# Deviations inverted tile group by tile group, constants streamed by TensorE, wide operands in routing

### Which function is being tuned?

```python
x = x + _L0_conv_ref(_ln_c(x), ...)          # attention, 12 heads, relative positions
t = _to_tokens(x)
t = t + _L0_ffn_ref(_ln_t(t), ...)           # 8 experts, the best one
x = _from_tokens(t, x)
x = x + _L1_conv_ref(_ln_c(x), ...)          # Fourier mixer
...                                          # 3 experts, one for each image
x = x + _L2_conv_ref(_ln_c(x), ...)          # attention
...                                          # 8 experts, the best two
x = x + _L3_conv_ref(_ln_c(x), ...)          # attention
...                                          # 8 experts, the best two
def _ln_t(v, eps=1e-05):
    m = jnp.mean(v, axis=-1, keepdims=True)
    s = jnp.var(v, axis=-1, keepdims=True)
    return (v - m) / jnp.sqrt(s + eps)
```

### Which lines change?

1. `norm_stats` is gone with its eight blocks. `take_stats` now works on a group of tiles: behind the `bn_stats` it waits for them and runs one `bn_aggr` for each tile, which gives `moments` (mean and variance). `invert_deviations` on GpSimd waits for the group, adds eps (`spread`) and raises to the power -1/2 for the tiles of the group alone. Groups are 8 tiles in the setup, 2 in attention, 4 in the Fourier mixer and behind the experts of layers 0 and 2, and 1 in the experts of layer 1. The six Fourier weights and the gate weights, which `norm_stats` fetched, are now fetched at the beginning of the block that uses them.
2. `stream_idle` lets TensorE multiply two constants (`ident`, stationary, and `iota`, 128 columns) into an unused place, `times` times, each of them two matmul instructions in the trace: 4 behind each of the last six steps of attention, 8 at the beginning of a routing, 24 or 44 (one or two picks) before the ranking products, 40 behind them, 12 at the end of a routing, 12 at the beginning of the experts, and 96 or 136 at the end of the experts of layers 0 and 2.
3. In routing the gate weights become the stationary operand and 392 token columns are streamed; the logits stand by expert, and four small transposes for each step bring them back by token. In the mapping `oh_tile` becomes stationary and the 128 columns of `oh_row` are streamed, and a copy and a transpose at the end turn the result. GpSimd builds one of the four `oh_tile` of a group.
4. The mixer weights of the next layer are fetched after 8 expert tiles are turned (layer 2) or after the first (layer 1). Loops of VectorE and ScalarE in routing, of VectorE in the Fourier mixer and in layer 1's experts are written out.

```diff
-    def take_stats(self, t):
-        t = bass.ds(t, 1)
-        return self.nc.vector.bn_stats(self.stats[:, t, :].squeeze(1), self.res[:, t, :].squeeze(1))
+    def take_stats(self, tiles, taken, count, s_moments):
+
+        dve = self.nc.vector
+        for t in tiles:
+            at = bass.ds(t, 1)
+            ins = dve.bn_stats(self.stats[:, at, :].squeeze(1), self.res[:, at, :].squeeze(1))
+        ins.then_inc(taken, 1)
+        dve.wait_ge(taken, count)
+        for t in tiles:
+            ins = dve.bn_aggr(self.moments[:, at, :].squeeze(1), self.stats[:, at, :].squeeze(1))
+        ins.then_inc(s_moments, 1)
+    def invert_deviations(self, first, tiles, eps, s_moments, s_spread, count):
+        pool = self.nc.gpsimd
+        pool.wait_ge(s_moments, count)
+        at = bass.ds(first, tiles)
+        pool.tensor_scalar(self.spread[:, at], self.moments[:, at, 1:2].squeeze(2), eps, None, ALU.add).then_inc(s_spread, 1)
+        pool.wait_ge(s_spread, count)
+        pool.tensor_tensor(self.rstd[:, at], self.spread[:, at], self.mhalf[:, at], ALU.pow)
...
+    m, n = scratch.shape
+    with pe.Fori(0, times // 4) as _:
+        for _ in range(4):
+            pe.matmul(scratch, chip.ident[:, 0:m], chip.iota[:, 0:n], start=True, stop=True)
 
 
...
-def norm_stats(chip, eps, loads=()):
...
-        @block.sync
-        def _(sp):
-            for dst, src, arrived in loads:
-                sp.dma_start(dst, src).then_inc(arrived, 16)
...
-            dve.tensor_tensor(chip.mean[:], even(1), odd(1), ALU.add)
...
-            dve.scalar_tensor_tensor(out=var[:], in0=dif[:], scalar=0.25, in1=var[:], op0=ALU.mult, op1=ALU.add).then_inc(s_var, 1)
-        @block.gpsimd
-        def _(pool):
-            pool.wait_ge(s_var, 1)
-            pool.tensor_tensor(chip.rstd[:], var[:], chip.mhalf[:], ALU.pow).then_inc(s_rstd, 1)
+            pool.wait_ge(zeroed, 2)
+            for k in range(PARTS):
+                chip.invert_deviations(k * TILES, TILES, MIXER_EPS, s_moments, s_spread, k + 1)
...
+            for jj in range(B):
+                chip.invert_deviations(2 * jj, 2, EXPERT_EPS, s_moments, s_spread, jj + 1)
...
+                if s >= UNITS + LAG:
+                    stream_idle(pe, chip, S[:, 0, 0:P], 4)
...
             def score(k, h):
                 pe.wait_ge(s_xTs, 2 * (k + 1))
                 pe.wait_ge(s_out, k + 1)
+                for kt in range(2):
+                    ins = pe.matmul(logits[0:experts, h, 0:PER * T], chip.wg[:, kt, 0:experts], xT[:, h, kt], start=kt == 0, stop=kt == 1)
+                ins.then_inc(s_logit, 1)
+            def by_token(k, h):
+                pe.wait_ge(s_out, k + 2)
                 for j in range(PER):
-                    for kt in range(2):
-                        ins = pe.matmul(logits[0:T, h, j * experts:(j + 1) * experts], xT[:, h, kt, j * T:(j + 1) * T],
-                                        chip.wg[:, kt, 0:experts], start=kt == 0, stop=kt == 1)
-                ins.then_inc(s_logit, 1)
+                    ins = pe.transpose(sums[:, 0, (k * PER + j) * experts:(k * PER + j + 1) * experts], lgT[:, h, j * T:(j + 1) * T],
+                                       chip.ident[0:experts, 0:experts])
+                ins.then_inc(s_by_token, 1)
+            stream_idle(pe, chip, sums[:, 1, 0:P], 8)
+            for k in range(STEPS + 2):
+                if k < STEPS:
+                    turn(k, k % 2)
+                if k == 0:
+                    pe.wait_ge(ex.gate_in, ex.gate_ready)
+                if 1 <= k <= STEPS:
+                    score(k - 1, (k - 1) % 2)
+                if k >= 2:
+                    by_token(k - 2, k % 2)
+
+            stream_idle(pe, chip, turned[:, 0, 0, 0:P], 4 * (1 + 5 * picks))
             pe.wait_ge(s_rank, 1)
...
+            stream_idle(pe, chip, turned[:, 0, 0, 0:P], 40)
+                pe.wait_ge(s_oh_pool, g + 1)
-                    ins = pe.matmul(logits[:, 0, 0:n_tiles], oh_row[:, g % 2, j], oh_tile[:, g % 2, j],
+                    ins = pe.matmul(logits[0:n_tiles, 0, 0:P], oh_tile[:, g % 2, j], oh_row[:, g % 2, j],
+            pe.wait_ge(s_codes, 1)
+            pe.transpose(logits[:, 1, 0:n_tiles], by_tile[:], chip.ident[0:n_tiles, 0:n_tiles]).then_inc(s_codes, 1)
+            stream_idle(pe, chip, turned[:, 0, 0, 0:P], 12)
+        @block.gpsimd
+        def _(pool):
+            pool.wait_ge(s_slots, 1)
...
+                for j in range(PICKS_G - POOL_J, PICKS_G):
+                    ins = pool.tensor_scalar(oh_tile[:, g % 2, j], chip.iota[0:T, 0:n_tiles], tile_of[:, n, t + j:t + j + 1],
+                                             chip.codes[:, n, t + j:t + j + 1], ALU.is_equal, ALU.mult)
+                ins.then_inc(s_oh_pool, 1)
+            for dst, src, arrived in ex.gate_loads + ex.loads:
                 sp.dma_start(dst, src).then_inc(arrived, 16)
...
             def take_logits(k, h):
                 dve.wait_ge(s_logit, k + 1)
-                dve.tensor_tensor(lg[:, bass.ds(k * PER, PER), :], logits[0:T, h, 0:PER * experts].rearrange("p (t e) -> p t e", t=PER),
-                                  chip.bs[:, 0:experts].unsqueeze(1).broadcast_to([T, PER, experts]), ALU.add).then_inc(s_out, 1)
-
+                dve.tensor_scalar(lgT[:, h], logits[0:experts, h, 0:PER * T], chip.bs[0:experts], None, ALU.add).then_inc(s_out, 1)
+            dve.wait_ge(s_by_token, STEPS)
+            scores = sums[:, 0, 0:NE].rearrange("p (t e) -> p t e", t=NT)
...
-                for j in range(PICKS_G):
+                for j in range(PICKS_G - POOL_J):
-            step(dve.tensor_copy(code[:], logits[:, 0, 0:n_tiles]))
+            dve.tensor_copy(by_tile[:], logits[0:n_tiles, 0, 0:P]).then_inc(s_codes, 1)
+            dve.wait_ge(s_codes, 2)
+            step(dve.tensor_copy(code[:], logits[:, 1, 0:n_tiles]))
...
+            if loads:
+                sp.wait_ge(s_T, 8 if xn is None else 1)
...
+                if out is None:
+                    for k in range(NT // PER):
+                        chip.invert_deviations(k * PER, PER, MIXER_EPS, s_moments, s_spread, k + 1)
...
+            stream_idle(pe, chip, scratch[:], 12)
...
+            if picks and out is None:
+                stream_idle(pe, chip, scratch[:], 56 + 40 * picks)
...
+                    chip.take_stats(range(t, t + PER), s_stats, t // PER + 1, s_moments)
...
-        norm_stats(chip, 1e-5, ex.gate_loads)
...
+        @block.sync
+        def _(sp):
+            for dst, src, arrived in weights.loads:
+                sp.dma_start(dst, src).then_inc(arrived, 16)
+        @block.gpsimd
+        def _(pool):
+            for g in range(STEPS):
+                chip.invert_deviations(g * TILES, TILES, EXPERT_EPS, s_moments, s_spread, g + 1)
```

More of the change, by code:

```diff
@@ L53 @@
 LAYERS = 4
+MIXER_EPS, EXPERT_EPS = 1e-6, 1e-5
 def tiles_bound(picks, experts):
@@ L1373, in _ @@
             norm(1)
-            with dve.Fori(0, STEPS - 2) as g:
+            for g in range(STEPS - 2):
                 shrink(g)
@@ L1403, in build @@
                     weights = FourierWeights(chip, room)
-                    norm_stats(chip, 1e-6, weights.loads)
                     fourier_mixer(chip, layer, weights)
```

139 lines of the change are left out of this document (61 added, 78 removed).

### What does the profiler show before the change?

The page is one execution under the profiler, slowest core; times in us unless marked ns, Lnnn a source line. Parts: engine busy times, 40 slices in busy tenths (PEclk is TensorE's granted clock), DMA queues, the critical chain, the costliest instruction groups (busy, mean ns, idle before and its releaser), DMA issues. The chain is left out here.

```text
span 2657.3 us, 56080 instructions
## 1 busy us (share of the span) xinstructions
PE 2277.1 (86%) x21128; PEld 1905.6 (72%) x21129; DVE 1181.8 (44%) x2642; ACT 967.0 (36%) x1610; POOL 377.3 (14%) x309
## 2 busy tenths in 40 slices
PE   5999997799395998999996799992999997789994
PEld 3767766699374995767766699991676766689994
DVE  4655553422553343655643622226465553622224
ACT  2344442244010443454542144440345453133331
POOL 2000000233000001000000034432010000034441
PEclk9799996799695998899995599995799998589997
DMA  5000005111102102000006111114000002411114
GB/s 141 2 8 8 14 2 173 38 39 36 50 0 81 39 15 62 2 8 8 15 2 187 53 39 38 40 36 122 18 8 8 8 9 50 143 33 39 38 40 125
DMA packets 67716, 118.02 MB, mean 44 GB/s; under 512 B 10482, under 2 KB 58824, under 8 KB 66272
## 3 DMA queue, kind: packets, MB, share of 16 engines
q1 hardware_dynamic: 52740, 84.96, 11.7%
q0 software_dynamic: 13920, 28.34, 3.5%
q10 hardware_dynamic: 896, 2.41, 0.3%
HBM read 72.17 MB, written 23.79 MB: 36 GB/s over the span
## 5 line engine op out<-in xcount | busy, mean ns | idle before, releaser
L1101 PE MATMUL pH_f<-xT_f,own_f 96*128 96x128 f32 (+3 forms) x4224 | 514.1, 279 | 2.0 <-DVE xT_f L1177 2.0
L1101 PEld LDWEIGHTS pH_f<-xT_f,own_f 96*128 96x128 f32 (+1 forms) x4224 | 498.9, 195 | 3.6 <-DVE xT_f L1177 3.6
L1110 PE MATMUL pY_f<-w,hT_f 128*128 (+1 forms) x2112 | 374.1, 327 | 3.0 <-DVE y_f L1188 3.0
L489 ACT ACTIVATE pt_a<-E_a 98x784 f32<-98x784 f32 x288 | 237.1, 823 | 380.9 <-PE E_a L653 380.8
L522 DVE TENSOR_REDUCE nm_a<-S_a 98x4 f32<-98x784 f32 x288 | 280.5, 974 | 195.3 <-PE S_a L641 189.9
L1110 PEld LDWEIGHTS pY_f<-w,hT_f 128*128 128x128 f32 (+1 forms) x2112 | 338.8, 186 | 4.4 <-issue 4.2
L1148 ACT ACTIVATE hT_f<-pH_f 128x384 f32<-128x384 f32 (+1 forms) x352 | 167.8, 477 | 470.1 <-PE pH_f L1101 470.1
L641 PE MATMUL S_a<-ka_a,qa_a 64*98 64x196 f32 x2304 | 275.9, 360 | 28.2 <-DVE qa_a L420 15.9
L641 PEld LDWEIGHTS S_a<-ka_a,qa_a 64*98 64x98 f32 x2304 | 176.9, 169 | 105.5 <-issue 66.8
L653 PE MATMUL E_a<-qa_a,ka_a 64*98 64x196 f32 x2304 | 242.8, 329 | 2.1 <-ACT pt_a L489 2.1
L1188 DVE TENSOR_TENSOR y_f<-pY_f,b 128x192 f32<-128x192 f32 (+1 forms) x176 | 63.0, 358 | 396.5 <-PE pY_f L1110 396.5
(11 more groups left out here) (179 smaller groups left out, 2601.0 us busy)
## 6 DMA issues: line engine op xcount, KB each, us to landing
w<-in_L_w_dram SPq DMA_DIRECT2D x6, 4608.0 KB
got_f<-expert_rows_out SPq DMA_DIRECT2D x40, 294.0 KB
ka_a<-onehot SPq DMA_DIRECT2D x6, 1568.0 KB, 10.6
ka_a<-kT_a SPq DMA_DIRECT2D x72, 98.0 KB, 2.9
expert_rows_in<-xn SPq DMA_DIRECT2D x3, 2352.0 KB
rel<-in_L_rel_dram SPq DMA_DIRECT2D x3, 1792.0 KB
w<-in_L_w_dram SPq DMA_DIRECT2D x2, 1728.0 KB
res<-in_x_dram SPq DMA_DIRECT2D x4, 588.0 KB
```

The source lines that it names most:

```text
L489: act.activation(pt[:, u % 4], E[:, :, 0:DUO], ACT.Exp).then_inc(s_exp, 1)
L1101: ins = pe.matmul(pH[:, k % 2, g, j * rows:(j + 1) * rows], own[0:kk, k % 2, kt, f:f + P], xT[0:kk, k % 2, kt], start=kt == 0, stop=kt == 1)
L1110: ins = pe.matmul(pY[:, 0:C], hT[:, k % 2, j], w2[:, bass.ds(e * (KF * C) + j * C, C)], start=j == 0, stop=j == KF - 1)
```

### How fast was the old version?

| what | value |
|---|---|
| median of 3 runs | 2665.09 us (2657.1 to 2666.94) |
| profiled execution | 2659.13 us, span of its trace 2657.3 us |
| TensorE busy / weight loads | 2277.1 us (86%) / 1905.6 us (72%) |
| VectorE, ScalarE, GpSimd busy | 1181.8, 967.0, 377.3 us |
| mean clock granted to TensorE | 0.886 of full speed |

### What did the forecast say?

TensorE sets the pace inside long stages; time is lost at seams and low-clock routings. Seams -41.8, +11.4, +6, routing -27.9 + 3, mapping -14.4, +1, first tiles -11.7 sum to -74.4: 2584.7, rounded 2585; range 2555 to 2635 (0.89).

### Faster or slower?

Change in run time: -2.4%.

The changed kernel takes 2601.05 us (median, 2594.25 to 2602.82) against 2663.07 for the kernel before: a ratio of 0.9763 with a 95% interval of 0.9738 to 0.9787. The profiled execution's span is 2600.8 us, 56.5 less than before. The forecast was 2585, or -74.4 by the profile: the side and the range were right, and some 18 us of the gain are missing.

The account below looks back on a forecast made before the run.

Parts of the forecast that it names:

- the 0.75 us of GpSimd: Seam behind attention's last pair: an addition, a hop and 0.34 us of power on GpSimd, within 2.05 us instead of 7.84.
- (0.6 + 1.1 + 0.9 = 2.6): Seams behind groups of four: VectorE, GpSimd and barrier take 2.6 us; -5.4 at layer 1's experts and at layer 3's attention.
- +1 a layer, +3: Attention: the 16 pairs of aggregates, 0.4 us each, cost 1 us a layer, 3 in all.
- +2 a layer: Attention's end: streams of 4, 0.95 us each, partly in TensorE's waits, two delaying work; 2 us a layer, 6 in all.
- that TensorE seldom waits for: Attention: the pairs load an engine TensorE seldom awaits, so +3 us in all; without that cover 6.4 a layer.
- the 1 us for a first step at 1.2 GHz: Routing loops: 1 us given back in each of three for a slow first step, +3 against -27.9.
- stays at 1.2 GHz: Rival, routing loop: clock stays low, steps of 4.7 us, loop 40 us, three times 15 us more: 2630; chance 0.15.
- 392 columns raised the clock: Argument against the low-clock routing: in layer 2's key projection a matmul of 392 columns went from 692 ns to 339 ns.
- One of the prediction's own signs of being wrong: Whole kernel: the prediction is wrong if TensorE's stream is what the next instruction waits for.
- about as long as VectorE's chains: Routing, streams before and behind the ranking (5.7 or 10.4, and 9.4 us): match VectorE's chains, so hardly cost time.
- 0.4, hidden: Mapping: GpSimd's one operation of 56 columns, priced between 0.12 and 1.3 us, takes 0.4 and is hidden.
- a price per instruction: Rival, seams and attention: each power costs 5.44 us whatever its size, queues on GpSimd; about 2725 us, slower.

Follow-up runs that it names:

- the early drain: Changed kernel with one more GpSimd drain ahead of the powers in the experts of layers 0 and 2: 2587.84 us, ratio 0.9717 to the kernel before.
- the one with fewer streams: Changed kernel without the streams in attention's last six steps and the long ones (96, 136) ending layers 0 and 2's experts: 2605.2 us, ratio 0.9806 to the kernel before.

### Why was the prediction right, and where it was not?

*Seams.* Right in kind at six of eight, each 0.3 to 1.1 us short, 3.6 in all. Behind attention the term mis-sized is the 0.75 us of GpSimd with its "0.34 us of power": GpSimd took 1.31 us (413.60 to 414.91 in layer 0), as the share of 0.17 us a column left out the 0.41 us of an instruction, and 0.71 us is what two columns take. The barrier's 0.9 us were 0.9 to 1.25. In the setup the powers lay under the wait for the weights, as forecast; its 1.1 us are mostly that wait itself, which ended 1.0 us later (21.59 for 20.58).

*The Fourier seam and the one ahead of layer 3's attention.* Here a step failed: "(0.6 + 1.1 + 0.9 = 2.6)" takes the barrier to be as dear as behind attention. Behind experts with indirect transfers it holds GpSimd's drain, 5.3 and 9.2 us, which VectorE's work on the fetched rows had hidden. That is 14.5 of the 18 us, and the early drain gave back 13.2 us of the median (12 by the ratios) and brought the kernel to 2587.84. That this is so near the 2585 forecast is partly luck: of the other stages, some gained 9.4 us more than forecast (groups at the experts' end, routing loops, mapping) and some 12 less (the other seams, attention, first tiles). The wait for the weights itself was as forecast.

*Groups at the experts' end.* +5.6 for +8.4: an item takes 2.88 us instead of 2.48, so that the aggregates cost 0.4 and the wait nothing.

*Attention.* "+1 a layer, +3" for the aggregates and "+2 a layer" for the streams were near in sum: 2.5 us measured, the aggregates 1.0 in the two twelfths and some 0.5 at the end, the streams 1.0. The step that failed is that an engine "that TensorE seldom waits for" costs no more than that: in half of the attentions with these pairs the clock fell where they stand, for 3 to 5 us, and in none of the nine without. The beginning of layer 2's attention, too, was 9.4 us longer (74.4 for 65.0). There the clock rises 22.7 us after the first product (999.14), where before it rose 8.8 after it, in the midst of the earlier trace rows, over the same instructions. This is no fixed cost of the change. In the version with all one-hots on VectorE and in the one with fewer streams the clock rose 8.8 us after the first product, and the beginning took 65.0 as before. Windows of the former, TensorE:

```profile
1007.97:1016.75 8.78, 8.78 (x28) 0.50 0.99 268
1016.75:1036.00 19.25, 18.70 (x67) 1.00 0.40 82
```

These two lost time in the eighth twelfth instead and took 390.0 and 389.1 us for the stage. In layers 0 and 3 of the changed kernel's profile the beginning was 3.2 and 5.4 us shorter than before, so that the three beginnings nearly cancel. Why the clock rises sooner or later there stays open; constants at the entry did not cure it.

*Routing.* The loop came as worked out, 2.51 us a step against 2.6, and the 1 us for a first step at 1.2 GHz was paid in layer 3 alone (1.7 us). The rival "stays at 1.2 GHz" forecast 40 us for it; 38.3 is what it takes without the constants. So the rival's mechanism was real, and what the prediction set against it, that "392 columns raised the clock", did not hold here: the streams decide. The Trainium skill's page "TensorE: Matmul & The Clock Gate", Part 4, says that transposes do not engage the full clock as other matmuls do. Turns and small transposes stand among the wide products here: the loop without constants (0.50) is in line with it, the one with them (1.00) shows that such a mixture can keep the clock once it is up.

*Ranking.* One of the prediction's own signs of being wrong came: in layers 2 and 3 TensorE's stream of 44 is what the next instruction waits for. In layer 3 the operand of the ranking products was ready at 2236.55 and the first of them began at 2238.00, behind the stream:

```profile
2236.12 0.43 DVE L870 TENSOR_TENSOR rb_r<-m_r 98x256 f32<-98x256 f32 x1
...
2238.00 0.60 PE L769 MATMUL sums_r<-rb_r,before 98*98 98x256 f32 x2
```

With 36 instead of 44 it began 1.4 us earlier. So "about as long as VectorE's chains" was wrong by that much there; the chains cost 0.8 us a layer more than before the change.

*Mapping.* -18.0 for -14.4: VectorE was the bound, at 1.23 us a group in layer 0 and 1.26 in layer 2 while the clock was full, not 1.35 to 1.4. Over the whole stage it was 1.34 and 1.40 in layers 2 and 3, where the clock was low for 3.4 and 6.8 us. "0.4, hidden" for GpSimd's operation was wrong in size (1.03 us for 32 columns, 1.16 for 56); that it was hidden all the same, by 0.1 to 0.2 us, was luck.

*First expert tiles.* 2.94 us for 2.84. In layers 2 and 3 the stage gained 1.4 and 1.7 instead of 3. In layer 1 the stream delays the first turn by 3.2 us and saves 6.8 behind it, as forecast in sum.

*A rival's price.* The 2725 us of "a price per instruction" are not the sum of their terms, 2584.7 + 41.8 + 3 x 17 + 20 = 2697.5. Nothing hangs on it: a power of two columns took 0.71 us, and the rival fell.

### What carries over to other kernels?

When work is moved to an engine's end of a block, ask what that engine's drain still owes: here GpSimd paid it for every indirect transfer, and whether it cost anything depended on who finished last. Two edits that act on the clock are not worth the sum of each alone; try the pair, and look at the granted clock of the stage, not at the engine's busy share. And pairs of instructions of 0.25 us, on an engine that is seldom waited for, cost 1 to 1.5 us a layer by themselves and, as far as nine attentions without them show it, up to 5 more by TensorE's clock.

### What did the runs show of the hardware?

- A drain of GpSimd took 82 to 83 ns for each indirect transfer since the last one (28 to 112 of them, 2.33 to 9.20 us), also 29 and 41 us after the last of them was issued.
- A power on GpSimd takes 0.41 us and 0.157 us a column (1 to 32 columns of 98 rows), a small scaled comparison 1.03 us for 32 columns and 1.16 for 56, where VectorE takes 0.29 to 0.31.
- TensorE streaming 392 columns, with turns between, for 36.4 of 38.4 us stayed at 1.2 GHz; entered at 2.4 GHz behind constants, the same loop stayed there (23.6 us), but for 3.4 us at its start in layer 3.
